# Gated cross-attention with experts: layer-norm statistics moved from VectorE to GpSimd, and the small jobs of a body in another order

## The diff under test

The arithmetic from the raw statistics to mean and reciprocal deviation moves to GpSimd, which uses a power of -0.5 and two Newton steps in place of an integer guess and three. It runs in two parts, the ten self columns at step 1 and the thirteen key columns at step 5. Bending (centre and gain) becomes one run of eight instructions on VectorE after job KV4, ScalarE scales one token tile after KV5 and the other after KV6, and both key tiles are scaled by GpSimd at step 5. The jobs are dealt to the steps anew.

```diff
-STEP_JOBS = {0: ["SP0", "KV0"], 1: ["SP1", "KV1"], 2: ["KV2", "KV3"], 3: ["KV4", "KV5"], 4: ["KV6", "OT"], 5: ["ST0"],
-             6: ["ST1", "KT0"], 7: ["MS0"], 8: ["MS1", "KT1"], 9: ["MX0", "MX1"], 10: ["NS", "MX2", "MX3"],
-             11: ["MX4"], 12: ["MX5", "MX6"], 13: ["MX7"], 14: ["NC"]}
+STEP_JOBS = {0: ["SP0", "SP1"], 1: ["KV0", "KV1"], 2: ["KV2", "KV3"], 3: ["KV4", "KV5"], 4: ["KV6", "OT"], 5: ["ST0"],
+             6: ["ST1"], 7: ["MS0", "KT0"], 8: ["MS1", "KT1"], 9: ["NS", "MX0", "MX1"], 10: ["MX2", "MX3"],
+             11: ["MX4", "MX5"], 12: ["MX6", "MX7"], 14: ["NC"]}
...
 # ScalarE, job KV
-                    if j == len(KV_TILES) - 1:
-                        act.wait_ge(norm_bias_done, self.pr + 1)
-                        for st in range(ST):
-                            for i, s in enumerate(SLICES):
...
+                    if j in SCALE_JOBS:                       # (5, 6)
+                        st = SCALE_JOBS.index(j)
+                        if st == 0:
+                            act.wait_ge(norm_bias_done, self.pr + 1)
+                        for i, s in enumerate(SLICES):
...
 # VectorE, jobs SP and KV
+                    if j == 1:
+                        last.then_inc(self_stats, 1)
...
                     if j == len(KV_TILES) - 1:
-                        for _ in self.norms(last, 1):
-                            pass
-                    if t0 + n == KT_TILES[0][1]:
-                        self.chain = self.norm_self(last)
-                    if j in NORM_JOBS:
-                        for _ in range(8):
-                            next(self.chain, None)
+                        last.then_inc(k_stats, 1)
+                    if j == BEND_JOB:                         # 4
+                        self.bend()
...
 # GpSimd
+            def moments(self, which, done):
+                lo, hi = ((0, 10), (10, 10 + CT))[which]
...
+                tt(s, me, mo, ALU.add)
+                tt(t, me, mo, ALU.subtract)
+                wait(tt(u, ve, vo, ALU.add))
+                tt(m, s, half, ALU.mult)
+                tt(v, t, eighth, ALU.mult)
+                wait(tt(u, u, per_n, ALU.mult))
+                wait(tt(v, v, t, ALU.mult))
+                wait(tt(v, v, u, ALU.add))
+                wait(tt(v, v, eps_w[:, lo:hi], ALU.add))
+                wait(tt(u, v, v, ALU.add))
+                wait(tt(y, u, minus_half, ALU.pow))
+                for i in range(POLISH):                       # 2
+                    wait(tt(t, y, y, ALU.mult))
+                    wait(tt(t, t, v, ALU.mult))
+                    wait(tt(t, three_halves, t, ALU.subtract))
+                    last = tt(y, y, t, ALU.mult)
+                    if i < POLISH - 1:
+                        wait(last)
...
-                    if prep and k in NORM_TILES:
-                        t0, t1 = NORM_TILES[k][0], sum(NORM_TILES[k])
-                        half = int(t0 > 0)
-                        pool.wait_ge(stat_step, self.pr * STAT_STEPS + (half + 1) * (STAT_STEPS // 2))
-                        if half == 0:
-                            self.key_terms()
...
+                    if prep and k == 1:
+                        pool.wait_ge(self_stats, self.pr + 1)
+                        self.moments(0, self_moments)
+                    if prep and k == 4:
+                        pool.wait_ge(norm_bias_done, self.pr + 1)
+                        self.key_terms()
+                    if prep and k == K_NORM_STEP:             # 5
+                        pool.wait_ge(k_stats, self.pr + 1)
+                        self.moments(1, None)
+                        for t0, n in KT_TILES:
+                            o = raw_k[:, t0:t0 + n, 1:D]
+                            nc.gpsimd.tensor_tensor(o, o, rstd[:, 10 + t0:10 + t0 + n].unsqueeze(2).to_broadcast([P, n, D - 1]),
+                                                    ALU.mult)
+                            nc.gpsimd.memset(raw_k[:, t0:t0 + n, 0:1], LEVER).then_inc(k_norm, 1)
                     if attend and ot and k == 1:
                         self.round_sum(yo[:], self.at - 1, ro_mag, ro_sum)
```

More of the change, by code:

```diff
@@ L341, in _ @@
                 nc.vector.reciprocal(cols[:, 27:30], cols[:, 24:27]).then_inc(eps_step, 1)
-                nc.vector.memset(eps_w[:], EPS).then_inc(eps_step, 1)
+                nc.vector.memset(eps_w[:], EPS / 2).then_inc(eps_step, 1)
                 dve.wait_ge(eps_step, 3)
@@ L345, in _ @@
                     w = [0, 0, 2, 2, 1][i % 5]
-                    last = nc.vector.tensor_scalar(eps_w[:, i:i + 1], cols[:, 27 + w:28 + w], EPS, None, ALU.mult)
+                    last = nc.vector.tensor_scalar(eps_w[:, i:i + 1], cols[:, 27 + w:28 + w], EPS / 2, None, ALU.mult)
                 dve.wait_ge(coef_step, 1)
@@ L405, in attention_block @@
         st_d = sb("st_d", [P, 10 + CT], F32)
+        consts = sb("consts", [P, 6], F32)
         mean = sb("mean", [P, 10 + CT], F32)
@@ L437, in attention_block @@
         kv_evac = sem("kv_evac")
-        stat_step = sem("stat_step")
+        self_stats = sem("self_stats")
+        k_stats = sem("k_stats")
+        consts_made = sem("consts_made")
+        moment_step = sem("moment_step")
+        self_moments = sem("self_moments")
         self_norm = [sem("self_norm0"), sem("self_norm1")]
+        bent_done = sem("bent_done")
         norm_bias_done = sem("norm_bias_done")
@@ L469, in attention_block @@
         CTX_HI_STEPS, CTX_LO_STEPS = (6, 10), (7, 11)
+        SCALE_JOBS = (5, 6)
         DVE_LO = 8
@@ L684, in job @@
                     nc.scalar.activation(v_hi[0:r, pp, ST + t0:ST + t0 + n, 0:D], o[:, :, D:2 * D], ACT.Copy).then_inc(kv_evac, 1)
-                    if j == len(KV_TILES) - 1:
-                        act.wait_ge(norm_bias_done, self.pr + 1)
-                        for st in range(ST):
-                            for i, s in enumerate(SLICES):
[L690 to L694, removed]
+                    if j in SCALE_JOBS:
[3 more added lines that the diff above has]
+                        for i, s in enumerate(SLICES):
+                            o = raw_self[:, st, s + 1:s + D]
+                            src = bent[:, st, i, 1:D] if i < 4 else o
+                            last = nc.scalar.activation(o, src, ACT.Identity, bias=norm_bias[:, st, i:i + 1],
+                                                        scale=rstd[:, st * 5 + i:st * 5 + i + 1])
+                        last.then_inc(self_norm[st], 1)
                 elif kind == "ST":
@@ L762, in attention_block @@
         X_STEPS = 2 * (2 + MOMENT_STEPS) + 2 + ST
-        NORM_JOBS = (3, 4)
+        BEND_JOB = 4
         Q_STEPS = 2
         MAG_STEPS = (3, 9)
-        STAT_STEPS = 2 * (1 + MOMENT_STEPS)
         class DVE(Body):
@@ L900, in job @@
                 jobs.step()
[L902 to L922, removed]
             def bend(self):
+                self.dve.wait_ge(self_moments, self.pr + 1)
                 for st in range(ST):
@@ L930, in bend @@
                                                        op0=ALU.subtract, op1=ALU.mult)
-                        yield
-            def norm_self(self, last):
-                yield from self.norms(last, 0, self.bend())
                 by_token = [x[:, 0:10].rearrange("p (t i) -> p t i", i=5) for x in (mean, rstd)]
+                nc.vector.scalar_tensor_tensor(out=norm_bias[:, :, 4], in0=by_token[0][:, :, 4], scalar=-1.0, in1=by_token[1][:, :, 4],
+                                               op0=ALU.mult, op1=ALU.mult).then_inc(bent_done, 1)
+                self.dve.wait_ge(bent_done, self.pr + 1)
                 nc.vector.scalar_tensor_tensor(out=norm_bias[:, :, 0:4], in0=bent[:, :, :, 0], scalar=-1.0, in1=by_token[1][:, :, 0:4],
-                                               op0=ALU.mult, op1=ALU.mult)
-                nc.vector.scalar_tensor_tensor(out=norm_bias[:, :, 4], in0=by_token[0][:, :, 4], scalar=-1.0, in1=by_token[1][:, :, 4],
                                                op0=ALU.mult, op1=ALU.mult).then_inc(norm_bias_done, 1)
-                yield
             def maxima(self, jobs):
@@ L1036, in attention_block @@
         ROUND_STEPS = {4: (0,), 8: (1,), 10: (2,), 11: (3,)}
-        NORM_TILES = {4: KT_TILES[0], 6: KT_TILES[1]}
+        POLISH = 2
+        MOMENT_WAITS = 6 + 4 * POLISH
+        K_NORM_STEP = 5
         class Pool(Body):
@@ L1050, in round_difference, with wait @@
                 nc.gpsimd.tensor_tensor(dst, q_sum[:], q_mag[:], ALU.subtract).then_inc(done, 1)
+            def moments(self, which, done):
+                lo, hi = ((0, 10), (10, 10 + CT))[which]
+                base, n = self.pr * (2 * MOMENT_WAITS + 1) + which * MOMENT_WAITS, [0]
+                tt = nc.gpsimd.tensor_tensor
+                def wait(ins):
+                    n[0] += 1
+                    ins.then_inc(moment_step, 1)
+                    self.pool.wait_ge(moment_step, base + n[0])
```

(14 more changed lines are left out.)

## The program it belongs to

```
B, S, SC, H, G, HPG, D = 8, 256, 1601, 256, 8, 2, 128
ln_out = ln(layernorm(x))
q, qx  = ln(fp8_linear(ln_out, wq)), ln(fp8_linear(ln_out, wqx))   # per head of 128
k, v   = ln(fp8_linear(ln_out, wk)), fp8_linear(ln_out, wv)        # 8 groups, 2 query heads each
kx, vx = split(ctx @ w_kv_x);  kx = ln(kx)                         # 1601 tokens of context
cat    = concat(softmax(q k^T) v, softmax(qx kx^T) vx)
x      = x + tanh(g_xattn) * (fp8(cat / smooth) @ wproj) * scales
x      = x + tanh(g_ffn) * (shared_expert(ln(x)) + top1_of_8_experts(ln(x)))
```

## The kernel as it stood

| | |
|---|---|
| median of three runs | 3852.6 us |
| profiled execution: time, span | 3849.6 us, 3847.5 us |
| TensorE, VectorE, ScalarE, GpSimd busy | 77%, 77%, 55%, 34% |
| a plain body (from one `kxT_lo` of 577 columns at 1195.73 to the next at 1243.43) | 47.70 us |
| VectorE busy in 1200 to 1250 us | 41.81 of 50 us |
| TensorE busy in 1200 to 1250 us, granted clock | 41.78 of 50 us, 1.00 |
| GpSimd busy in 1200 to 1250 us | 16.80 of 50 us |

### Its profile

How to read it: one execution, slowest core, us unless ns; L and a number is a source line. 1 busy time by engine, 2 the same in 40 slices (tenths; PEclk the granted TensorE clock), 3 DMA queues, 4 the chain that set the end, 5 groups by cost and what they waited for, 6 DMA issues and landing times. The chain is left out here.

```text
span 3847.5 us, 82472 instructions
## 1 busy us (share of the span) xinstructions
PE 2980.7 (77%) x27075; PEld 2192.5 (57%) x27075; DVE 2955.7 (77%) x8517; ACT 2126.6 (55%) x4659; POOL 1293.5 (34%) x1400
## 2 busy tenths in 40 slices
PE   0588877788878887887888787888788788885476
PEld 0366656565656665665656565666566566663243
DVE  6688887888788887888788878888788878774322
ACT  0356655565556665666556565665566556662222
POOL 2233343334233332334333333333233433332502
PEclk9899999999999999998999898998999899997799
DMA  5000000000000000000000000000000000002312
GB/s 188 26 7 7 3 15 24 7 6 15 24 4 7 4 21 21 7 3 15 24 7 6 12 24 8 7 3 21 19 7 6 15 12 7 7 7 96 105 35 66
DMA packets 44567, 86.57 MB, mean 22 GB/s; under 512 B 4624, under 2 KB 28560, under 8 KB 43408
## 3 DMA queue, kind: packets, MB, share of 16 engines
q1 hardware_dynamic: 42640, 77.54, 6.0%
q0 software_dynamic: 1536, 4.20, 0.3%
HBM read 69.38 MB, written 12.34 MB: 21 GB/s over the span
## 5 line engine op out<-in xcount | busy, mean ns | idle before, releaser
L1093 POOL TENSOR_TENSOR p_lo<-p_f,p_hi 128x512 f16<-128x512 f32 x448 | 533.7, 1191 | 1671.8 <-ACT p_hi L734 1670.7
L625 PE MATMUL o_ps<-v_hi,p_hi 128*128 128x129 f16 (+1 forms) x3840 | 751.3, 230 | 4.2 <-DVE yo L966 3.8
L627 PE MATMUL o_ps<-v_hi,p_lo 128*128 128x129 f16 (+1 forms) x3840 | 749.0, 229 | 0.0
L626 PE MATMUL o_ps<-v_lo,p_hi 128*128 128x128 f16 (+1 forms) x3840 | 748.3, 228 | 0.0
L733 ACT ACTIVATE p_f<-score 128x512 f32<-128x512 f32 (+1 forms) x960 | 572.4, 596 | 222.9 <-PE score L606 206.5
L734 ACT ACTIVATE p_hi<-score 128x512 f16<-128x512 f32 (+1 forms) x960 | 578.0, 602 | 0.0
L884 DVE TENSOR_REDUCE mx<-work 128x1 f32<-128x802 f32 x512 | 488.6, 985 | 47.2 <-PE work L555 45.3
L535 PE MATMUL work<-wkv_hi,ctx_hi 128*128 128x256 f16 (+3 forms) x1664 | 456.7, 274 | 33.1 <-DVE v_lo L854 32.9
L535 PE MATMUL work<-wkv_lo,ctx_hi 128*128 128x256 f16 (+3 forms) x1664 | 454.8, 273 | 0.0
L535 PE MATMUL work<-wkv_hi,ctx_lo 128*128 128x256 f16 (+3 forms) x1664 | 454.6, 273 | 0.0
L625 PEld LDWEIGHTS o_ps<-v_hi,p_hi 128*128 128x128 f16 (+1 forms) x3840 | 396.0, 103 | 43.0 <-DVE yo L966 4.7
(11 more groups left out here) (259 smaller groups left out, 6665.8 us busy)
## 6 DMA issues: line engine op xcount, KB each, us to landing
smooth<-inv_smooth SPq DMA_DIRECT2D x64, 256.0 KB, 3.2
ctx_in<-in_ctxT SPq DMA_DIRECT2D x16, 800.5 KB, 4.3
e_stage<-in_w_gu SPq DMA_DIRECT2D x18, 512.0 KB, 4.9
w_stage<-in_w_self SPq DMA_DIRECT2D x8, 768.0 KB, 6.9
e_stage<-in_w_dn SPq DMA_DIRECT2D x9, 512.0 KB, 4.8
w_stage<-in_w_proj SPq DMA_DIRECT2D x4, 1024.0 KB, 7.2
x_slots<-v_lo SPq DMA_DIRECT2D x1, 2944.0 KB, 11.2
e_xb<-x_slots SPq DMA_DIRECT2D x23, 128.0 KB, 2.1
```

What stands on the lines that cost most here:

```text
L625: nc.tensor.matmul(o, ph, v_hi[0:r, ap, k, :], start=first and j in (0, 3), stop=False, skip_group_check=True)
L626: nc.tensor.matmul(o[:, 0:D], ph, v_lo[0:r, ap, k, :], start=False, stop=False, skip_group_check=True)
L627: last = nc.tensor.matmul(o, pl, v_hi[0:r, ap, k, :], start=False, stop=final, skip_group_check=True)
L1093: nc.gpsimd.tensor_tensor(p_lo[0:r, m % RING, :], p_f[0:r, m % RING, :], p_hi[0:r, m % RING, :], ALU.subtract).then_inc(plo_pool, 1)
```

## A guess before measuring

The prediction took the longer chain through GpSimd's serial statistics to bound each body: some 63 bodies each grow by 4 to 5 us, about 270 us in all, giving 4,120 us, range 3,900 to 4,230.

## Timing with the edit

The kernel now needs 19.1% more time.

The kernel after takes 4585.9 us (median of four runs, 4580.9 to 4592.4) against 3852.6 us: ratio 1.1907, 95% interval 1.1886 to 1.1928. It is slower by 733 us, 11.6 us for each of the 63 bodies that attend one group and prepare the next. The loss lies in these bodies: from the first `kxT_lo` of 577 columns (the last step of turning a group's keys) to the last it is 3277.6 us before (152.74 to 3430.35) and 4009.4 after (154.80 to 4164.20), and what follows the last one takes 417 and 420 us.

A forecast was written before the change was run, and what follows sets the result against it.

The forecast's parts named there:

- 8 us of serial statistics off VectorE: Plain body, self projection to end of key statistics: 4.5 us for five key columns, about 3.5 for the other columns.
- stand ahead of the rounding sum: On GpSimd the first group delays the sum from 1218.2 to 1222.6: a new 4 us stall of VectorE and TensorE.
- the maxima over the context scores 5 us late: End of the longer chain through key moments, key scaling and GpSimd's difference: score maxima 5 us later than before.
- The new job order: Near the score maxima, the new order gives back under 1 us.
- 4.8 us of steps, perhaps 5 with the power: Nineteen GpSimd instructions, fifteen waited for, take about 4.8 us; with the power, which no row prices, perhaps 5.
- The step price: One waited GpSimd step of the statistics takes 0.28 us, from start to start.
- the difference 7.7 us late: GpSimd's difference behind the key scaling, ended at 1238.3 before, would end at about 1246.

## Looking back

### Why the prediction had the direction and the path right and the size wrong

The main cause: the statistics' arithmetic became two serial runs on GpSimd, 7.6 and 8.1 us long in a body that took 47.7 us before, and other engines' work waits behind both. With each run cut to one instruction, and all else of the change kept, the kernel took 3786.8 us in place of 4585.9. That is 799 us, more than the whole loss of 733. Of these, 342 go when the second run alone is cut (4244.2 us) and the other 457 when the first is cut too; 283 go when only the two powers, one in each run, are replaced by products (4302.5 us).

- *The change takes 8 us of serial statistics off VectorE in a body.* Right as work (VectorE's busy time fell by 479 us, 7.6 a body; 1.6 us of the 8 were one instruction held up beside GpSimd's key scaling), but the stretch was not worth 8 us: with the arithmetic of the statistics gone from both engines the kernel is only 66 us faster than before, and a plain body takes 47.96 us against 47.70. VectorE was almost without a gap there, but the time freed did not shorten a plain body (the 66 us lie mostly in one body of eight, which takes about 50.9 us in place of 57.5). Which wait sets a plain body's end was not isolated.
- *The first run would stand ahead of the rounding sum, stall VectorE, and through it TensorE, by 4 us.* The path was right, the stall longer: VectorE waits 6.61 us for the sum, TensorE 6.09 us for VectorE. With the sum put ahead of the run, and the same GpSimd work, the kernel took 4300.7 us.
- *The second run, key scaling and the difference of tile 7 (the low half of that tile's probabilities) would make the maxima over the context scores 5 us late.* The path was right: TensorE waits 3.93 us for the scaled keys and 1.16 us for that difference. The size was not: in one plain body the maxima begin 15.2 us later (51.6 us into the body, 36.4 before).
- *The new job order costs nearly nothing.* Right: alone in the kernel before it took 3856.7 us, ratio 1.0018 (1.0009 to 1.0028) to the kernel before measured beside it.
- *A run is 4.8 us of steps, perhaps 5 with the power.* This is the step that failed. The step price held (0.28 us from start to start), but I had no row for the power and gave it 0.2 us above an ordinary step. It takes 1.95 us on ten columns and 2.43 on thirteen; with a product in its place the kernel took 4302.5 us, 283 us less. Steps that run beside certain VectorE instructions stretch besides: one of 0.21 us took 0.66 while VectorE made the low half of a tile, and such steps add 0.9 and 0.8 us to the two runs. The power is not the whole miss: without it the kernel is still 182 us above the forecast.
- *TensorE's clock was left out.* After the 6.09 us wait TensorE goes on at a lower granted clock, 0.60 in the next 6 us (a matmul of 0.27 us took 0.42). With matmuls that nobody reads put into its two longest waits the clock stood at 1.00 behind both and the kernel took 4475.2 us, 111 us less. The Trainium skill says of this, in "TensorE: Matmul & The Clock Gate", Part 1, that the throttled state is the default and that activity releases it; the trace agrees, with 1.00 while TensorE worked through its wait and 0.60 where it had stood still for 6.09 us.

Laid beside the forecast, that plain body, counted from the reciprocal with which VectorE takes the last outputs, differs in four places. The rounding sum ends 6.2 us later than before, where 4.4 were forecast: 1.8 us more, from the longer first run. From there to the second run it takes 16.4 us where the forecast had 13.8. The matmuls at the lower clock account for about that, by estimate: those from 1456.54 to 1461.65, 5.1 us, would have taken 2.6 at the pace of the same matmuls just behind them. The second run, key scaling and difference take 12.6 us (the last ends at 1483.73), not 9.6 (5, 3.4 and 1.16). And the forecast had the difference 7.7 us late but the maxima only 5, though it named a reason (the new order) for less than 1 of these 2.7 us; in the trace the difference is 15 us late and the maxima as well. The four come to about 10 us, against 10.2 between the 15.2 measured and the 5 forecast. This is one body; over all 63 the mean loss is 11.6 us, where 4.3 were forecast.

### What to carry to other kernels

Before work moves to an engine that idles, look at what stands behind it in that engine's program order and who waits for that: one third of GpSimd was in use here, and 16 us a body of small serial steps cost 733 us because a sum, the scaled keys and a difference that others needed came after them. Price each operation of the moved chain by a row of that engine; where no row has it, widen the range to what a slow operation would do, or measure it alone. And look at the granted clock behind each new stall of TensorE: behind the 6.09 us wait here the work ran at 0.60, while a wait of 3.10 us in the kernel before left it at 1.00.

### What the runs showed of the hardware that I had not expected

A GpSimd power of 128x10 takes 1.95 us and of 128x13 2.43 us, where a product of the former shape takes 0.20: about 0.16 us for each further column, worked out from the two.

VectorE and GpSimd hold each other up, both ways. With the rounding sum put ahead of the first run, eight bending instructions of two SBUF inputs took 4.96 us beside a GpSimd difference and a rounding step of 1.24 and 2.17 us, against 2.18 us without them. In the kernel before, the first statistics instruction of the last five key columns on VectorE took 1.74 us where its neighbours took 0.15 to 0.17, and ended at 1232.24, within 0.02 us of GpSimd's key scaling (1230.33 plus 1.89). The other way round, a GpSimd step of 0.21 us took 0.66 from 1412.49 on, while VectorE made a low half of two SBUF inputs (1412.39 to 1413.08). The Trainium skill, in "GPSIMD Engine Reference", section 8, names this contention for VectorE instructions with two SBUF inputs; the traces agree, with the 4.96 us above.
